# Second attention of a two-layer block: layer norms written one slot later, behind the next subtraction, and a reordered prologue

### What does this kernel compute?

```python
x = x + attention0(layernorm(x), ctx)          # 16 heads of 64
x = x + ffn0(layernorm(x))                     # 8 experts, top 2
x = x + attention1(layernorm(x), ctx, mask)    # 16 heads of 8: this part changes
h = layernorm(x)
x = x + silu(h @ sg.T) * (h @ su.T) @ sd.T + routed_expert(h)   # 16 experts, top 1

# attention1, per batch of 32: x is 128 x 128, ctx is 77 x 128
q, k, v = heads(x @ Wq.T + bq), heads(ctx @ Wk.T + bk), heads(ctx @ Wv.T + bv)
out = softmax(where(mask == 0, -inf, q k^T / sqrt(8))) v
return concat(out) @ Wo.T + bo
# layernorm: (x - mean) / sqrt(var + 1e-5), no scale or shift
```

### What was edited?

The writes of the normalised rows move from the end of a slot to the place right behind the subtraction of the following slot. So statistics taken in an even slot are now those of results (pair i-2), written in the odd slot; those of inputs (pair i+3) are taken in an odd slot and written in the next even one. Results run one pair later throughout (LAG = 3) and the tail handles two pairs. In the prologue the subtraction of slot 0 stands ahead of the work on pair 1, and the sums of slot 0 and the statistics of pair 2 follow inside slot 0.

```diff
+LAG = 3
@@ in_slots @@
-    for i in range(2):
+    for i in range(LAG):
         pair(i)
-    with engine.Fori(2, PAIRS - 4) as i:
+    with engine.Fori(LAG, PAIRS - 4) as i:
@@ GpSimd, slot1 @@
                 if isinstance(b, int) and b == 0:
                     fetch_results(3, 0)
+                    root_inputs(2)
...
-                if s == 0 and between(i, 0, PAIRS - 3):
-                    root_inputs(i + 2)
-                if s == 1 and past(i, 1):
-                    root_results(i - 1)
+                if s == 0 and past(i, 2):
+                    root_results(i - 2)
+                if s == 1 and between(i, 0, PAIRS - 4):
+                    root_inputs(i + 3)
@@ VectorE, slot1 @@
                 subtract_max1(b, s)
                 if isinstance(b, int) and b == 0:
+                    combine(1)
+                    input_statistics(1)
+                    norm_inputs(1).then_inc(c["xh"], 1)
+                    sums1(0, 0)
                     combine(2)
+                    input_statistics(2)
+                if s == 0 and between(i, 0, PAIRS - 3):
+                    normed = norm_inputs(i + 2)
+                    if isinstance(i, int) and i < 2:
+                        normed.then_inc(c["xh"], 1)
+                if s == 1 and past(i, 2):
+                    norm_results(i - 2).then_inc(c["xh"], 1)
...
                 dve.drain()
-                if s == 0 and between(i, 0, PAIRS - 3):
-                    input_statistics(i + 2)
-                if s == 1 and past(i, 1):
-                    result_statistics(i - 1)
-                sums1(b, s)
-                if s == 0 and between(i, 0, PAIRS - 3):
-                    normed = norm_inputs(i + 2)
-                    if isinstance(i, int) and i == 0:
-                        normed.then_inc(c["xh"], 1)
-                if s == 1 and past(i, 1):
-                    norm_results(i - 1).then_inc(c["xh"], 1)
+                if s == 0 and past(i, 2):
+                    result_statistics(i - 2)
+                if s == 1 and between(i, 0, PAIRS - 4):
+                    input_statistics(i + 3)
+                if past(b, 1):
+                    sums1(b, s)
@@ VectorE, prologue and tail @@
-            for i in range(2):
-                combine(i)
-                input_statistics(i)
-                norm_inputs(i).then_inc(c["xh"], 1)
+            combine(0)
+            input_statistics(0)
+            norm_inputs(0).then_inc(c["xh"], 1)
             in_slots(dve, slot1)
             residual1(NB - 2)
+            dve.drain()
+            result_statistics(PAIRS - 2)
+            norm_results(PAIRS - 2).then_inc(c["xh"], 1)
             residual1(NB - 1)
@@ TensorE and ScalarE: results i - 2 become i - LAG; the tails turn two more pairs @@
             attend1(NB - 1, 1)
+            turn_rows1(PAIRS + 2, inputs=False)
             project1(NB - 1)
-            turn_rows1(PAIRS + 2, inputs=False)
+            router_logits1(PAIRS - 2)
+            pe.wait_ge(c["rl_moved"], PAIRS - 1)
+            turn_rows1(PAIRS + 3, inputs=False)
             router_logits1(PAIRS - 1)
```

More of the change, by code:

```diff
@@ L382, in _ @@
             with sp.Fori(0, PAIRS) as i:
-                sp.wait_ge(c["xh"], i + 4)
+                sp.wait_ge(c["xh"], i + LAG + 2)
                 sp.dma_start(rows_all[:, bass.ds(2 * i, 2), :], xf[:, :, :]).then_inc(c["stored"], 16)
@@ L566, in slot1 @@
                     fetch_results(i + 4, 0)
-                if s == 0 and between(i, 0, PAIRS - 3):
-                    root_inputs(i + 2)
-                if s == 1 and past(i, 1):
-                    root_results(i - 1)
+                if s == 0 and past(i, 2):
+                    root_results(i - 2)
+                if s == 1 and between(i, 0, PAIRS - 4):
+                    root_inputs(i + 3)
             in_slots(pool, slot1)
             normalise1(NB - 1, 1)
+            root_results(PAIRS - 2)
             root_results(PAIRS - 1)
@@ L734, in keep_xT @@
             def keep_xT(i):
-                act.wait_ge(c["xt_moved"], i + 4)
+                act.wait_ge(c["xt_moved"], i + LAG + 2)
                 nc.scalar.copy(xT_all[:, bass.ds(i * 2 * P, 2 * P)], xfT).then_inc(c["xt_kept"], 1)
@@ L775, in slot1 @@
                 if s == 0:
-                    if between(i, 0, PAIRS - 2) or past(i, 2):
-                        move_xT1(i + 1, inputs=between(i, 0, PAIRS - 2), results=past(i, 2))
+                    if between(i, 0, PAIRS - 2) or past(i, LAG):
+                        move_xT1(i + 1, inputs=between(i, 0, PAIRS - 2), results=past(i, LAG))
                     if between(i, 0, PAIRS - 2):
@@ L780, in slot1 @@
                 else:
-                    if past(i, 2):
-                        act.wait_ge(c["rl"], i - 1)
+                    if past(i, LAG):
+                        act.wait_ge(c["rl"], i - LAG + 1)
                     if between(i, 0, PAIRS - 2):
                         move_q1(i + 1)
-                    if past(i, 2):
-                        move_logits1(i - 2)
+                    if past(i, LAG):
+                        move_logits1(i - LAG)
                 move_v1(b, s)
@@ L792, in slot1 @@
                     move_pT1(b - 1, 2)
-                if s == 1 and past(i, 2):
-                    keep_xT(i - 2)
+                if s == 1 and past(i, LAG):
+                    keep_xT(i - LAG)
                 if past(b, 1):
@@ L804, in _ @@
             move_xT1(PAIRS + 1, inputs=False)
-            keep_xT(PAIRS - 2)
-            move_logits1(PAIRS - 2)
+            keep_xT(PAIRS - LAG)
+            move_logits1(PAIRS - LAG)
             for g in range(4):
@@ L809, in _ @@
             move_oT1(NB - 1)
[L810 to L813, removed]
+            for i in (PAIRS - 2, PAIRS - 1):
+                act.wait_ge(c["xt_kept"], i)
+                move_xT1(i + LAG + 1, inputs=False)
+                keep_xT(i)
+                move_logits1(i)
             act.wait_ge(L1.step, 1)
@@ L1234, in norm_results @@
                 dve.wait_ge(c["rstd_f"], i + 1)
-                free = [(c["xt"], i + 3)]
+                free = [(c["xt"], i + LAG + 1)]
                 if past(i, 1):
@@ L1686, in router_logits1 @@
             def router_logits1(i):
-                pe.wait_ge(c["xt_moved"], i + 4)
+                pe.wait_ge(c["xt_moved"], i + LAG + 2)
                 for s in range(2):
@@ L1695, in slot1 @@
                 if s == 0:
-                    if between(i, 0, PAIRS - 2) or past(i, 2):
-                        turn_rows1(i + 1, inputs=between(i, 0, PAIRS - 2), results=past(i, 2))
+                    if between(i, 0, PAIRS - 2) or past(i, LAG):
+                        turn_rows1(i + 1, inputs=between(i, 0, PAIRS - 2), results=past(i, LAG))
                     if between(i, 0, PAIRS - 2):
@@ L1702, in slot1 @@
                         queries1(i + 1)
-                    if past(i, 2):
-                        router_logits1(i - 2)
+                    if past(i, LAG):
+                        router_logits1(i - LAG)
                 values1(i, s)
@@ L1714, in slot1 @@
                         pe.wait_ge(c["q_moved"], i + 2)
-                    if past(i, 2):
-                        pe.wait_ge(c["rl_moved"], i - 1)
+                    if past(i, LAG):
+                        pe.wait_ge(c["rl_moved"], i - LAG + 1)
                 pe.wait_ge(c["v_moved"], b + 1)
@@ L1740, in _ @@
             turn_rows1(PAIRS + 1, inputs=False)
-            router_logits1(PAIRS - 2)
-            pe.wait_ge(c["rl_moved"], PAIRS - 1)
+            router_logits1(PAIRS - LAG)
+            pe.wait_ge(c["rl_moved"], PAIRS - LAG + 1)
             transpose_probs1(NB - 1, 1, 0)
```

### What does the profiler show before the change?

How to read it: one execution, slowest core, us unless ns; L and a number is a source line. 1 busy time by engine, 2 the same in 40 slices (tenths; PEclk the granted TensorE clock), 3 DMA queues, 4 the chain that set the end, 5 groups by cost and what they waited for, 6 DMA issues and landing times.

```text
span 1176.2 us, 25091 instructions
## 1 busy us (share of the span) xinstructions
PE 1017.3 (86%) x7952; PEld 771.0 (66%) x7952; DVE 654.1 (56%) x1395; ACT 517.1 (44%) x1075; POOL 577.5 (49%) x723
## 2 busy tenths in 40 slices
PE   6999999999999971999999924888888998895993
PEld 5677777777777760999999912555555565464862
DVE  4467676666757643222222223899999885641223
ACT  2555555555555630444343301555555465321630
POOL 1222434243343435455555445667776652376656
PEclk9999999999999975999999955899999797797997
DMA  9612212122211213111111114000000000011424
GB/s 329 219 56 67 58 51 60 42 60 62 79 55 51 61 52 99 35 50 47 47 47 47 32 29 154 20 23 22 25 25 22 18 10 10 5 43 57 143 73 116
DMA packets 97742, 73.59 MB, mean 63 GB/s; under 512 B 8288, under 2 KB 92512, under 8 KB 97312
## 3 DMA queue, kind: packets, MB, share of 16 engines
q1 hardware_dynamic: 91552, 60.39, 16.7%
q0 software_dynamic: 6144, 12.60, 3.7%
HBM read 30.49 MB, written 38.27 MB: 58 GB/s over the span
## 4 chain that ended last, share of the span: by engine, by line
PE 54%; DVE 15%; POOL 11%; issue 10%; DMA 3%; ACT 3%; DVEq 2%; SPq 1%; POOLq 0%; ACTq 0%
PE ps L1574 13%; PE ps L1587 6%; PE ps L1378 6%; PE ps L1395 5%; PE ps L1406 4%; PE ps L1415 4%; PE ps L1441 4%; PE ps L1383 3%; POOL oT L533 3%; POOL xrows L454 3%; POOL ew L589 2%; DVE smax L1246 2%; DVE xh L81 2%; DVE ssum L1253 2%; DVE xf L81 2%
## 5 line engine op out<-in xcount | busy, mean ns | idle before, releaser
L408 POOL TENSOR_TENSOR sc<-sc,rinv 128x616 f32<-128x616 f32 x64 | 76.4, 1214 | 220.8 <-DVE rinv L947 220.8
L1192 DVE TENSOR_TENSOR kbd<-ps,qT 128x512 f32<-128x512 f32 (+1 forms) x96 | 60.0, 625 | 213.6 <-PE ps L1574 207.1
L1574 PE MATMUL ps<-qT,rows_all 128*128 128x128 f32 x1344 | 172.1, 281 | 2.3 <-ACT qT L684 1.7
L1574 PEld LDWEIGHTS ps<-qT,rows_all 128*128 128x128 f32 x1344 | 161.1, 196 | 8.0 <-ACT qT L684 6.9
L466 POOL COPY rows_all<-ew 128x1024 f32 (+1 forms) x120 | 92.8, 785 | 111.4 <-PE ps L1574 105.4
L624 ACT COPY pT<-ps 77x512 f32<-77x512 f32 x128 | 71.4, 581 | 118.4 <-PE ps L1406 118.4
L1659 PE MATMUL ps<-ident,sc 128*77 128x128 f32 x512 | 83.3, 300 | 16.7 <-POOL sc L518 16.3
L1587 PE MATMUL ps<-rows_all,kbd 128*128 128x128 f32 x672 | 90.9, 276 | 0.1
L518 POOL TENSOR_TENSOR sc<-sc,rinv 128x616 f32<-128x616 f32 x64 | 77.2, 1226 | 24.3 <-DVE rinv L1255 24.2
L725 ACT COPY pT<-ps 77x512 f32<-77x512 f32 x128 | 71.0, 577 | 40.7 <-PE ps L1659 39.9
L1415 PEld LDWEIGHTS ps<-pT,vv 77*64 77x64 f32 x1024 | 55.2, 139 | 47.9 <-issue 25.8
(11 more groups left out here) (210 smaller groups left out, 2004.0 us busy)
## 6 DMA issues: line engine op xcount, KB each, us to landing
yrows<-zeros SPq DMA_DIRECT2D x16, 1088.0 KB, 5.6
ew<-in_ew SPq DMA_DIRECT2D x1, 6144.0 KB, 18.8
sc<-xrows SPq DMA_DIRECT2D x72, 64.0 KB, 1.8
yrows<-sc SPq DMA_DIRECT2D x72, 64.0 KB, 1.5
rows_all<-xf SPq DMA_DIRECT2D x32, 128.0 KB, 2.0
xrows<-zeros SPq DMA_DIRECT2D x1, 3072.0 KB, 15.6
ew<-in_ew SPq DMA_DIRECT2D x1, 3072.0 KB, 10.5
sc<-xrows SPq DMA_DIRECT2D x12, 256.0 KB, 2.8
```

The lines of the kernel that those rows point to most:

```text
L408: nc.gpsimd.tensor_tensor(p, p, rinv[:, s, k * HALF_HEADS:(k + 1) * HALF_HEADS].unsqueeze(2) .broadcast_to([P, HALF_HEADS, SK]), ALU.mult) ...
L1574: mm = nc.tensor.matmul(ps[:, bank, o:o + P], step_in[:, s, at:at + P], xgT[:, s, k * P:(k + 1) * P], start=True, stop=True)
```

### How long did it take before?

| what | value |
|---|---|
| median of 3 runs (lowest, highest) | 1174.94 us (1174.28, 1177.9) |
| the profiled execution: its time, its span | 1178.01 us, 1176.2 us |
| 700 to 720 us of the span: busy PE, DVE; granted clock | 5.71, 6.08 us; 0.50 |
| 850 to 960 us of the span: busy PE, DVE, ACT, POOL | 95.62, 101.23, 59.40, 71.14 us |
| starts of the maxima of four slots near the end, by the chain of waits | 937.36, 945.03, 952.27, 959.86 us |
| starts of the maxima, first and last slot | 703.1 and 981.1 us |

### What did the forecast say?

The prediction took VectorE, never idle in steady pairs, as the bound, with TensorE's 14.8 us a pair and late slots' 15.0 next. Gains of 16 + 4 - 1 = 19 us gave 1156 us, range 1147 to 1167.

### Did it help?

The kernel now needs 3.1% less time.

The changed kernel took 1143.14 us, median of 4 runs (1135.5 to 1145.42), beside 1176.42 us before, median of 4 (1174.28 to 1179.94). The recorded ratio of the runs is 0.9685, 95% interval 0.964 to 0.973; the two medians alone give 0.972. The profiled executions took 1144.93 and 1178.01 us, 33.1 us apart.

The account below looks back on a forecast made before the run.

Parts of the forecast that it names:

- The main cause: Two-row writes at slot ends, second attention: 2.46 and 1.51 us against 0.60 beside idle GpSimd, an excess of 2.8 us a pair.
- coupled, I expect 15.4 us: Steady pairs of the second attention: 15.4 us with engines coupled, 1.6 us less for each of some ten pairs, 16 us.
- VectorE alone: Steady pairs of the second attention: VectorE by itself would need 17.0 - 2.8 + 0.7 = 14.9 us a pair.
- What stays of the hold: Write behind the subtraction: it meets only the mask multiply and small copies, and 0.7 us a pair of excess stays.
- TensorE's floor: Second attention: TensorE is busy 95.62 of 110 us, 14.8 us a pair, so the next bound is near.
- The second floor: Late slots without input norms are 7.5 us apart, 15.0 us a pair.
- The start: Before slot 1: the fetch awaited until 721.58 stays, but statistics, sums and write no longer follow it; about 4 us gained.
- The tail: End of the attention: it turns two pairs instead of one and gives back perhaps 1 us.
- The strongest case against: Each slot: GpSimd finishes last, its scaling slides under the write's new place, 0.3 us a pair lost, 1178 us; slower 0.04.

### Why was the prediction right in its cause and too low in its gain?

The forecast was 1156 us, 19 us less, and 1147 to 1167 as its range; the kernel took 1143 us, some 33 us less, below the range. A slot is one batch, a pair two slots; "slots 3 to 30" is the time from the start of slot 3 to that of slot 30.

**The main cause, named rightly: VectorE's write of the normalised rows was held while GpSimd's scaling ran.** VectorE writes the two normalised rows of a pair with tensor_scalar, 0.60 us beside an idle GpSimd. At the end of a slot GpSimd scales the probabilities, released by the reciprocal just ahead of the write, and VectorE's write was held until the scaling gave way: 2.46 us for the inputs, 1.51 us for the results, on the engine that set the pace (VectorE was busy 80.1 of 84.9 us there). Behind the next subtraction the writes take 0.83 and 0.69 us. The pair fell by as much as the writes did, 2.4 us, from 16.97 to 14.6 us. It is shown, not only argued: with the order of before untouched and only the form of the write changed to one that GpSimd does not hold (tensor_scalar with an accumulator), the kernel took 1147.5 us, and 27.3 of the 31.7 us gained in slots 3 to 30 were there. That form leaves out the multiplication, but it is not faster for that: in the new order, where little was held, it took 1144.7 us, as the changed kernel did. With the new order and the input write alone put back beside the scaling the kernel took 1189 us; with that and the free form, 1146 us.

The Trainium skill, in SBUF — State Buffer, section Who interferes with whom, says that VectorE and GpSimd share a pair of ports as an exclusive lock, that tensor_scalar can take a two-port mode and so contend for it, and that its form with an accumulator does not. The runs agree on both counts: 2.46 us held, 0.7 us in the other form, beside the same scaling.

**The step that failed: the forecast of the next bound, "coupled, I expect 15.4 us", a gain of 1.6 us in each of ten pairs.** It took 14.9 us for VectorE alone, 14.8 and 15.0 us as floors, and 15.4 us with the engines waiting for each other. The steady pair took 14.54 us. The measured gain was 2.4 us in each of eleven pairs, some 27 us rather than 16; with the 3.7 us of the next point and 1.2 us in slot 3 that is the 31.7 us of slots 3 to 30. Its terms were mis-sized. What stays of the hold was put at 0.7 us a pair; measured it is 0.83 + 0.69 - 1.20 = 0.3 us. TensorE's floor was taken too high: 14.8 us of busy time a pair came from the stretch of 850 to 960 us of the kernel before, which held the pair that ran at a mean clock of 0.67; five pairs at full clock show 71.67 / 5 = 14.3 us of busy time, and after the change 69.48 / 5 = 13.9. The second floor, 15.0 us, was twice the mean of three late slots, two of them of the longer odd kind and with a held write in them; the two whole late pairs from 945.03 to 974.24 took 29.21 / 2 = 14.6. And the half microsecond put on top of VectorE's 14.9 us for the coupling of the engines did not come: VectorE alone would need 17.0 - 2.45 = 14.5 us, late pairs in which it has least to do take 14.56 us, and the steady pair is 14.54.

**What no term had: the clock.** In the kernel before one pair took 20.72 us at a mean granted clock of 0.67 where its neighbour took 16.98 at 1.00, 3.7 us more. Some 0.9 us of that is a longer hold, as the write of the inputs took 3.33 us there (934.03), over the mask multiply too. That pair was counted as ordinary. After the change the mean over slots 3 to 30 is 1.00, and so it is in all three runs with the free form; in the run with the prologue alone the fall came again (18.79 us at 0.73), and with the held write put back the mean was 0.88. Before the falls TensorE stood for VectorE's subtraction, 1.25 us in the kernel before and mostly 2.2 us with the write put back. But the kernel before has the same wait (1.24 to 1.29 us) in nine pairs that did not fall, so that the waits bring the falls is likely and not shown, and what picks the pair stays open.

**The start: 4 us forecast, none came.** The step was that the expert rows that VectorE waits for ahead of slot 1 come when they came before, with less work behind them. They were there at 725.57 rather than 721.58, and slot 1 began at 726.40 rather than 726.38. With the subtraction of slot 0 put ahead, VectorE waits 5.6 us for the scores before it turns to pair 1, so pair 1's statistics and GpSimd's root for it come late (705.67 rather than 701.79), and with them the fetches queued behind that root. The attention itself began 2.6 us later in that execution (its first fetched rows at 688.21 rather than 685.60), so in its own time the start gained at most 2.6 us; with the reordered prologue alone the kernel took 1178.6 us beside 1177.2, no difference.

**The tail: 1 us loss forecast, none came.** From the last maxima to the end it took 1176.2 - 981.1 = 195.1 us before and 1143.1 - 948.9 = 194.2 after.

**The strongest case against** was that GpSimd becomes the last to finish and its scaling slides under the new place. GpSimd is busy 61.05 of 72.68 us in the pairs with fetches, with short gaps at the fetches, but the late pairs without fetches take the same 14.6 us, and in the pair shown the scaling ended 0.35 us ahead of the write.

### What carries over to other kernels?

An elementwise instruction that takes 2 to 6 times its time in one place of a kernel and not in another (0.60 us against 1.51, 2.46 and 3.65 here) may be held, and then the time is to be had without removing work: look at what the other engine runs in the same microseconds, and move it behind an instruction that is not held, or write it in a form that isn't. A floor for the next bound should be read from whole pairs in stretches at full granted clock only, or it hides part of the gain. And an order that puts one engine's long wait ahead of the work that releases another's fetches can give back what it saves.

### What did the runs show of the hardware that was not expected?

- A held row is not held for a fixed number of GpSimd's instructions. In the write of 2.46 us each of the two rows was held over one scaling (1.28 and 1.26 us). In the write of 1.51 us the first row passed in 0.35 us and the second was held over one scaling (1.25 us). In the write of 3.65 us the second row was held over two scalings and the mask multiply (3.38 us). With the input write put back both of the last two kinds came, and GpSimd's root, scalings and mask followed each other without a gap in both. The second row started some 0.3 us before the end of the root in all five long holds of the steady pairs, and some 0.1 us after the start of the scaling in all four short ones; what decides is open.
- Holding VectorE cost more than the hold: with the input write put back it grew by 1.75 us a pair in the mean, but the pair took 18.3 us rather than 14.6, with TensorE's mean granted clock at 0.85 rather than 1.00.
- An instruction with two inputs can be lengthened too: in the kernel after, one scalar_tensor_tensor that started at 738.73 with the mask multiply (0.70 us) took 0.84 us instead of 0.35. That is one row of one trace; nothing was run on it.
